# Router logits of three token chunks: which operand TensorE holds and which it streams

**Profile.** How to read it: one execution, slowest core, us unless ns; L and a number is a source line. 1 busy time by engine, 2 the same in 40 slices (tenths; PEclk the granted TensorE clock), 3 DMA queues, 4 the chain that set the end, 5 groups by cost and what they waited for, 6 DMA issues and landing times.

```text
span 609.9 us, 12823 instructions
## 1 busy us (share of the span) xinstructions
PE 564.1 (92%) x5053; PEld 332.2 (54%) x5053; DVE 435.4 (71%) x797; ACT 397.9 (65%) x771; POOL 194.7 (32%) x192
## 2 busy tenths in 40 slices
PE   5899899989999999999999998899999999999991
PEld 4433333334343343433334444479889898898981
DVE  4789879996889968899894257646765757755620
ACT  1677799977988879898888720054655555646641
POOL 4048030043600335100194020230633625427324
PEclk9999999999999999999999999999999999999997
DMA  8600000001000000000000150012634645346123
GB/s 277 229 1 1 1 1 3 2 1 37 2 35 2 2 36 1 37 1 2 36 35 2 37 172 2 27 46 101 139 103 105 164 123 130 108 105 163 18 25 34
DMA packets 23759, 35.76 MB, mean 59 GB/s; under 512 B 3443, under 2 KB 16148, under 8 KB 23572
## 3 DMA queue, kind: packets, MB, share of 16 engines
q1 hardware_dynamic: 17556, 26.56, 13.2%
q0 software_dynamic: 6144, 8.39, 8.0%
HBM read 26.56 MB, written 8.39 MB: 57 GB/s over the span
## 4 chain that ended last, share of the span: by engine, by line
PE 68%; DVE 17%; ACT 5%; issue 4%; POOL 3%; DMA 1%; SPq 0%; POOLq 0%; ACTq 0%; DVEq 0%
PE ps L1578 15%; PE ps L1571 15%; PE ps L1363 11%; DVE mquart L958 11%; PE ps L1350 6%; PE ps L1329 5%; PE ps L1265 3%; ACT probs L703 2%; PE ps L1241 2%; POOL xn L500 2%; PE ps L1387 1%; PE ps L1405 1%; PE ps L1418 1%; PE ps L1540 1%; PE ps L1549 1%
## 5 line engine op out<-in xcount | busy, mean ns | idle before, releaser
L958 DVE TENSOR_REDUCE mquart<-ps 128x2 f32<-128x802 f32 x256 | 241.7, 987 | 34.4 <-PE ps L1329 31.1
L703 ACT ACTIVATE probs<-ps 128x512 f32<-128x512 f32 (+1 forms) x416 | 222.2, 599 | 23.8 <-PE ps L1350 20.9
L1363 PE MATMUL ps<-probs,vp 128*32 128x256 f32 (+1 forms) x1664 | 132.7, 391 | 4.2 <-ACT osb L612 4.2
L1205 DVE TENSOR_TENSOR h1l<-hf,h1h 128x512 fp32r<-128x512 f32 x64 | 44.1, 690 | 70.7 <-ACT hf L815 70.7
L1329 PE MATMUL ps<-kpad,qrows 64*128 64x401 bf16 x512 | 90.0, 337 | 3.7 <-DVE mquart L958 3.1
L1350 PE MATMUL ps<-qfull,kpad 64*128 64x256 bf16 (+1 forms) x832 | 87.9, 272 | 1.8 <-ACT xf L625 0.6
L814 ACT ACTIVATE h1h<-ps,b1T 128x512 fp32r<-128x512 f32 x64 | 43.9, 686 | 61.1 <-PE ps L1571 60.9
L1578 PE MATMUL ps<-w2h,h1h 128*128 128x256 f32 x256 | 73.8, 288 | 1.4 <-DVE h1l L1205 0.7
L1578 PE MATMUL ps<-w2l,h1h 128*128 128x256 f32 x256 | 72.4, 283 | 0.0
L1578 PE MATMUL ps<-w2h,h1l 128*128 128x256 f32 x256 | 72.3, 283 | 0.0
L582 POOL DMA_INDIRECT out<-eo,idx_put x32 | 54.8, 1713 | 29.6 <-ACT eo L824 20.4
(11 more groups left out here) (175 smaller groups left out, 702.3 us busy)
## 6 DMA issues: line engine op xcount, KB each, us to landing
w1raw<-in_L_ffn_w SPq DMA_DIRECT2D x16, 512.0 KB, 4.3
w2raw<-in_L_ffn_w SPq DMA_DIRECT2D x16, 512.0 KB, 4.6
xs<-in_x SPq DMA_DIRECT2D x4, 512.0 KB, 7.5
ctx_sb<-in_ctx SPq DMA_DIRECT2D x3, 512.0 KB, 5.9
out<-xs SPq DMA_DIRECT2D x3, 512.0 KB, 4.5
x_rows<-x SPq DMA_DIRECT2D x3, 512.0 KB, 2.6
b2b<-in_L_ffn_b SPq DMA_DIRECT2D x1, 1024.0 KB, 11.9
out<-xs SPq DMA_DIRECT2D x2, 256.0 KB, 2.0
```

The lines of the kernel that those rows point to most:

```text
L703: nc.scalar.activation(out_p, ps[0:w, next_bank(), :], ACT.Exp, scale=float(SCALE)).then_inc(s_ex, 1)
L958: nc.vector.tensor_reduce(mquart[:, u % 2, t, a, :, kq], ps[:, b:b + 2, 0:MAXW], AX.X, ALU.max).then_inc(s_mr, 1)
L1205: nc.vector.tensor_tensor(h1l[:, f, :], hf[:, f % 2, :], h1h[:, f, :].bitcast(F32), ALU.subtract).then_inc(s_hl, 1)
L1363: last = mm(ps[32 * hh:32 * hh + 32, PV, 0:UW], vp[0:w, kt, g, hh, :], probs[0:w, step % PROBS, hh, :], start=(kt == 0), stop=(kt == NKT - 1))
```

**Timings so far.**

| what | before |
|---|---|
| time, median of 3 runs | 611.17 us (611.14 to 612.07) |
| the profiled execution's own time | 611.78 us |
| its span in the trace | 609.9 us |
| TensorE (PE) busy | 564.1 us, 92% |
| VectorE (DVE) busy | 435.4 us, 71% |
| ScalarE (ACT) busy | 397.9 us, 65% |
| GpSimd (POOL) busy | 194.7 us, 32% |
| chain that ended last, TensorE's share | 68% |
| router matmuls, line 1405 | 64, of 228 to 277 ns, from 180.0 to 359.2 us |

**Reference program.**

```python
x = x + tanh(g_xattn[0]) * xattn(layernorm(x), ctx, ctx, ...)
...
xf = layernorm(x).reshape(-1, 256)
logits = xf @ router_w + router_b          # router_w is 256 x 8
scores = softmax(logits, axis=-1)
G, idx = top_k(scores.T, 512)
...                                         # experts on the chosen rows, added back
```

**Modification.** For chunks 0 to 2 the router's weights are the loaded operand and the tokens stream. GpSimd makes a copy of the weights early on, padded from 8 to 32 columns with zeros. At key tile 10 all four token tiles are computed, each into its own 32 columns of the array and so its own 32 partitions of one bank; ScalarE copies the bank to `lgT`. At key tile 12 one transposition turns it back, and ScalarE takes the 8 useful of each 32 columns to `lg`. The last chunk's router stays as it was, under another name.

```diff
+        rw_pad = ar("rw_pad", [P, KD, 32])
+        lgT = ar("lgT", [P, P])
...
             def add_rb(c):
-                pool.wait_ge(s_lgr, 2 * (c + 1))
+                pool.wait_ge(s_lgr, c + 1)
...
             rstd_1(1)
+            nc.gpsimd.memset(rw_pad[:, :, :], 0.0).then_inc(s_rp, 1)
+            pool.wait_ge(s_rwts, 64)
+            pool.wait_ge(s_rp, 1)
+            nc.gpsimd.tensor_copy(rw_pad[:, :, 0:E], rw_sb[:, :, :]).then_inc(s_rp, 1)
             pool.wait_ge(s_bob, 1)
             add_bo(0)
...
-            def take_L(c, half, bank):
-                act.wait_ge(s_R, 2 * c + half + 1)
-                t = CT * c + UQ * half
-                take(lg[:, t:t + UQ, :], ps[:, bank, 0:UQ * E].rearrange("p (t e) -> p t e", e=E), s_lgr)
+            def take_R(c, bank):
+                act.wait_ge(s_R, c + 1)
+                take(lgT[:, :], ps[:, bank, 0:P], s_lt)
+
+            def take_L(c, bank):
+                act.wait_ge(s_R2, c + 1)
+                take(lg[:, CT * c:CT * c + CT, :], ps[:, bank, 0:P].rearrange("p (t j) -> p t j", j=32)[:, :, 0:E], s_lgr)
...
-            def router(c, half, bank):
-                pe.wait_ge(s_Xt, KD * LAST + half + 1 if c == LAST else KD * (c + 1))
-                for i in range(UQ):
-                    last = route(ps[:, bank, E * i:E * i + E], UQ * half + i)
-                last.then_inc(s_R, 1)
+            def router(c, bank):
+                pe.wait_ge(s_rp, 2)
+                pe.wait_ge(s_Xt, KD * (c + 1))
+                for k in range(KD):
+                    for t in range(CT):
+                        last = mm(ps[32 * t:32 * t + 32, bank, 0:P], rw_pad[:, k, :], x2T[:, k, P * t:P * t + P],
+                                  start=(k == 0), stop=(k == KD - 1))
+                last.then_inc(s_R, 1)
+
+            def turn_router(c, bank):
+                pe.wait_ge(s_lt, c + 1)
+                nc.tensor.transpose(ps[:, bank, 0:P], lgT[:, :], ident).then_inc(s_R2, 1)
...
-                    if c > 0 and (r, kt) in ROUTER_AT:
-                        half = ROUTER_AT.index((r, kt))
-                        router(c - 1, half, next_act((s_lgr, 2 * (c - 1) + half + 1)))
+                    if c > 0 and (r, kt) == ROUTER_AT[0]:
+                        router(c - 1, next_act((s_lt, c)))
+                    if c > 0 and (r, kt) == ROUTER_AT[1]:
+                        turn_router(c - 1, next_act((s_lgr, c)))
```

More of the change, by code:

```diff
@@ L260, in build @@
         s_nm, s_lgr = sem("max_negated"), sem("logits_taken")
+        s_rp, s_lt, s_R2 = sem("router_weights_padded"), sem("router_taken"), sem("router_turned")
         s_mm, s_mr, s_mp, s_mpl, s_qf = [sem(n) for n in ("max_scores", "max_reduced", "max_parts", "max_placed", "q_full")]
@@ L778, in _ @@
                         take_X(c - 1, X2_AT.index((r, kt)), next_bank())
-                    if c > 0 and (r, kt) in ROUTER_AT:
-                        take_L(c - 1, ROUTER_AT.index((r, kt)), next_bank())
+                    if c > 0 and (r, kt) == ROUTER_AT[0]:
+                        take_R(c - 1, next_bank())
+                    if c > 0 and (r, kt) == ROUTER_AT[1]:
+                        take_L(c - 1, next_bank())
                     if (u, kt) == HALF_BACK:
@@ L1021, in take_L_half @@
             def take_L_half(half, bank):
-                dve.wait_ge(s_R, 2 * LAST + half + 1)
+                dve.wait_ge(s_R, LAST + half + 1)
                 t = CT * LAST + UQ * half
@@ L1401, in transpose_x2_half, with router_half @@
                 last.then_inc(s_X, 1)
-            def route(out_t, t):
+            def router(c, bank):
+                pe.wait_ge(s_rp, 2)
+                pe.wait_ge(s_Xt, KD * (c + 1))
                 for k in range(KD):
-                    last = mm(out_t, x2T[:, k, P * t:P * t + P], rw_sb[:, k, :], start=(k == 0), stop=(k == KD - 1))
-                return last
-            def router(c, half, bank):
-                pe.wait_ge(s_Xt, KD * LAST + half + 1 if c == LAST else KD * (c + 1))
-                for i in range(UQ):
-                    last = route(ps[:, bank, E * i:E * i + E], UQ * half + i)
+                    for t in range(CT):
[5 more added lines that the diff above has]
+                nc.tensor.transpose(ps[:, bank, 0:P], lgT[:, :], ident).then_inc(s_R2, 1)
+            def router_half(half, bank):
+                pe.wait_ge(s_Xt, KD * LAST + half + 1)
+                for i, t in enumerate(part_tiles(LAST, half)):
+                    for k in range(KD):
+                        last = mm(ps[:, bank, E * i:E * i + E], x2T[:, k, P * t:P * t + P], rw_sb[:, k, :], start=(k == 0), stop=(k == KD - 1))
                 last.then_inc(s_R, 1)
@@ L1501, in _ @@
                     if (u, kt) == HALF_ROUTER:
-                        router(LAST, 0, next_dve((s_lg, LAST + 1)))
+                        router_half(0, next_dve((s_lg, LAST + 1)))
             for k in range(NKT - 2, NKT):
@@ L1516, in _ @@
             keep_busy(3)
-            router(LAST, 1, 2)
+            router_half(1, 2)
             keep_busy(13)
```

**Estimate beforehand.** The prediction took TensorE's chain of waits as the bound at the router: about 1.0 us saved a chunk, 3.0 us in all, four fifths kept, 2.4 us, giving 608.8 us, range 607.5 to 610.8 us.

**After the run.** Change in run time: -0.42%.

| what | before | after |
|---|---|---|
| time, median | 611.61 us (6 runs, 610.51 to 612.52) | 608.91 us (6 runs, 608.53 to 609.64) |
| ratio to before | | 0.9958, 95% interval 0.9945 to 0.9971 |
| profiled execution, own time | 611.78 us | 608.61 us |
| span in its trace | 609.9 us | 606.8 us |
| TensorE busy | 564.1 us, 92% | 561.9 us, 93% |

The kernel is faster by 2.7 us; the interval of the ratio puts that between 1.8 and 3.4 us.

What follows compares the result with a forecast made beforehand.

Steps and rivals of the forecast that it cites:

- The router lies on the path: Third unit of chunks 1, 2 and 3: the previous chunk's router holds TensorE's chain 1.84 us each, hidden by nobody.
- The size of the new router: Router on TensorE: 16 passes at an estimated 36 ns take about 0.57 us, or 1.14 us if length doesn't matter.
- The turn: One transposition on TensorE turning the logits back: 0.15 us, perhaps 0.25 us with its drain.
- ScalarE and VectorE: At the router, they wait 0.46 and 1.03 us and gain too; ScalarE's larger copy costs 0.1 us within its wait.
- The half microsecond: GpSimd's memset and copy of padded weights, ahead of the second chunk's normalisation: half a microsecond, lost in slack.
- The fifth that is given back: A few microseconds later, ScalarE's exponentials or VectorE's reductions take some of 3.0 us back; four fifths, 2.4 us, kept.
- the slower side: Short passes pay 71 ns, the turn waits for ScalarE's copy, exponentials slip: about 611.5 us; chance of slower 0.05.

**Why the prediction was right.**

The measured cause of the 2.7 us (608.91 against 611.61 us, ratio 0.9958): in each of three chunks TensorE is the engine that everything waits for where the router stands, and there the router's hold on it fell from 1.84 to 0.83 us, because four token tiles now run beside each other in four column groups of the array; of the 1.01 us saved, 0.80 us remain in each of three chunks, 2.4 us in all.

- **The router lies on the path.** The prediction said that the router's 1.84 us a chunk were hidden by nobody. With TensorE's hold put back to 1.60 us by repeated work, everything else of the change staying, the gain per chunk fell from 0.80 to 0.24 us, which is 1.84 less 1.60.
- **The size of the new router.** It was forecast from the product with the values, also in four column groups, at half its 71 ns a pass: 16 passes in 0.57 us. Measured, 0.57 us. The time goes with the streamed columns here, and the 1.14 us that the prediction gave for a pass whose cost doesn't depend on its length didn't come. With all tiles in one column group the same 16 passes took 1.86 us, the exponentials fell 1.63 us behind those of the kernel before over the three chunks, and the kernel took 613.63 us, where the kernel before took 611.36 us beside it. So the four groups make it 3.3 times as fast, and the whole gain hangs on them; turning the operands round would alone have lost. The Trainium skill, "TensorE: Matmul & The Clock Gate", section "Measured speedup vs the span model", gives 2.38 times for three column groups with 512 streamed columns. The trace agrees in direction: four groups with 128 columns, at 3.3 times.
- **The turn.** Forecast 0.15 us, perhaps 0.25 us with its drain; a single one holds the chain for 0.26 us, and each one repeated behind it adds 0.11 us (two held 0.37 us). A price taken from a row of four was too low for one that stands alone, by 0.11 us, and the upper figure of the prediction was the right one.
- **ScalarE and VectorE.** The prediction said that ScalarE's larger copy would cost 0.1 us more and fit into the wait that it had: it takes 0.28 us instead of 0.18 us, and the wait fell from 0.46 to 0.22 us. VectorE's idle time at the two places fell from 1.03 and 1.08 us to 0.76 and 0.35 us, as TensorE came back earlier.
- **GpSimd.** The half microsecond that clearing and filling the padded weights was forecast to take, in slack, is 0.46 us (50.51 to 50.97 us), and the padding alone in the kernel before left its time at a ratio of 1.0000.
- **The fifth that is given back.** The prediction took 0.6 of 3.0 us off, because ScalarE's exponentials or VectorE's reductions would set the pace a few microseconds later. The size is right, 0.21 us a chunk, and of the two reasons it is ScalarE: TensorE, earlier now, waits 0.2 us for the last exponential of the unit to free one of the three banks. With the turn done twice, 0.11 us more on TensorE, the gain per chunk stayed 0.80 us and the time 608.91 us, so TensorE has that slack. VectorE took nothing back that a trace shows: it was itself released by TensorE at both places. The price in the prediction was a share put on by judgement, not worked out: that its size came out right is luck, while one of its two reasons held. It could have been read from the trace of the kernel before: the last exponential ended at 183.67 us and the score matmuls that need its bank began at 184.25 us, 0.58 us later. In the kernel after, 0.06 us pass between the two (182.26 to 182.32 us), so there was room for 0.52 us where 0.73 us were taken away, and 0.21 us came back.
- **The rest of the difference.** 2.4 us are traced, 2.7 us are measured, and the interval, 1.8 to 3.4 us, holds both. Against the 26 executions of the kernel before that were timed beside the experiments (611.36 us) the difference is 2.45 us. The trace pair differs by 3.1 us, because this execution after began its exponentials 1.16 us earlier and then lost 0.3 us in the selection of the experts' rows. The first varies with the execution: with the padding alone in the kernel before, the exponentials began 1.09 us earlier and the median time was unchanged. The forecast time, 608.8 us, lies nearer to the measured 608.91 us than the forecast saving, 2.4 us, does to the measured 2.7 us: it started from the 611.17 us of three runs, where six gave 611.61 us, and that closeness is luck too.

The prediction gave the slower side 611.5 us, on the ground that short passes might pay the full 71 ns. They held 36 ns each in four column groups. The danger of this form showed with all tiles in one group: 116 ns a pass where nothing runs beside it.

**What to carry to other kernels.**

In this kernel a matmul with few output columns per tile was worth turning round only together with column groups: hold the narrow operand, stream the wide one, and give each tile its own 32 columns; price it by a row of the same kernel in the same groups, scaled by the streamed columns. Count a saving only up to the point where the engine behind has its buffer ready: here 0.73 us were taken away where ScalarE's ring of three banks had 0.5 us of room, and 0.2 us came back as a wait. In two traces of single executions follow one engine's unchanged instructions and look at where the lead steps; the offset with which they begin need not be the change's.

**What the runs showed that was not expected.**

TensorE's granted clock fell for some 3 us in two of six profiled executions, where the experts' first rows are gathered. In the kernel after it was 0.50, 1.2 in place of 2.4 GHz, from 391.5 to 394.7 us. In the kernel after the filler matmuls of that place, three of 512 columns, took 1.28 us where the kernel before took 0.65 us. Chain of waits, kernel after, 385 to 397 us:

```profile
387.84 3.28 DMA toks<-x_rows,idx_get
...
391.67 1.28 PE ps L1442 x3
...
393.38 1.28 PE ps L1442 x3
...
395.10 0.65 PE ps L1442 x3
```

and kernel before, 395 to 445 us:

```profile
394.09 3.73 DMA toks<-x_rows,idx_get
...
398.31 0.65 PE ps L1418 x3
```

The chain names the gather, but TensorE was not idle for it: it ran filler matmuls most of the time. In the kernel after it was busy for 2.45 of the 3.40 us from 387.8 to 391.2 us, with no gap over 0.6 us, and then the clock fell; in the kernel before it was busy for 2.24 of the 3.80 us from 394.1 to 397.9 us, with a gap of 1.17 us, and the clock stayed. The granted clock of 385 to 400 us was 0.89 in the kernel after and 0.90 with all tiles in one column group, and 1.00 in the other four. The lead changed across the selection and the gather (from unit 15 to the first `h1l`) by -0.31 and -0.77 us in the two with the lower clock, and by +0.31 us with TensorE's time put back by repeated work, +0.34 us with the turn done twice and -0.32 us with the padding alone, so part of that scatter is of another kind; what set off the fall isn't settled by these runs.

A float32 transposition of 128 columns costs 0.26 us of the chain alone and 0.11 us for each that follows on the same operand, and a float32 pass of 128 columns in a single column group 0.116 us, where four transpositions in a row in the kernel before, of four different tiles, hold 0.59 us, 0.147 us each.
